# Four written orders of work in an attention loop, written anew

**Trace summary.** How to read it: one execution, slowest core, us unless ns; L and a number is a source line. 1 busy time by engine, 2 the same in 40 slices (tenths; PEclk the granted TensorE clock), 3 DMA queues, 4 the chain that set the end, 5 groups by cost and what they waited for, 6 DMA issues and landing times. The chain is left out here.

```text
span 918.0 us, 25978 instructions
## 1 busy us (share of the span) xinstructions
PE 844.5 (92%) x9488; PEld 622.6 (68%) x9488; DVE 680.6 (74%) x2475; ACT 629.9 (69%) x1190; POOL 677.8 (74%) x607
## 2 busy tenths in 40 slices
PE   4789999999999999999999999988688999998985
PEld 2257777777767777776776777776556777776642
DVE  7678788987988898898798889778654555544447
ACT  3578889898888888889888888877423344443405
POOL 8566566589879968977986996893664777777756
PEclk9799999999999999999999999999899999999998
DMA  5697798755433445435443344400524444444148
GB/s 156 148 284 227 236 245 237 204 121 137 112 88 101 126 103 135 112 77 118 134 117 89 99 114 103 128 32 13 162 78 149 131 121 135 115 136 124 45 183 300
DMA packets 103263, 125.60 MB, mean 137 GB/s; under 512 B 21870, under 2 KB 64445, under 8 KB 102240
## 3 DMA queue, kind: packets, MB, share of 16 engines
q1 hardware_dynamic: 94400, 108.53, 43.0%
q0 software_dynamic: 8736, 15.41, 5.3%
HBM read 32.96 MB, written 41.25 MB: 81 GB/s over the span
## 5 line engine op out<-in xcount | busy, mean ns | idle before, releaser
L2255 POOL TENSOR_TENSOR PL<-PF,PH 128x1280 f16<-128x1280 f32 x121 | 318.0, 2628 | 85.6 <-ACT PH L1588 85.0
L1820 DVE CUSTOM_DVE_ANT_0 JUNK<-PS,M 128x256 f16<-128x256 f32 (+3 forms) x512 | 224.3, 485 | 37.0 <-PE PS L1214 35.3
L1582 ACT ACTIVATE PF<-PS 128x512 f32<-128x512 f32 (+1 forms) x384 | 190.4, 521 | 74.6 <-PE PS L1247 68.7
L2297 POOL DMA_INDIRECT y_rows<-BIG,Q x145 | 140.9, 972 | 54.2 <-issue 34.1
L1588 ACT ACTIVATE PH<-PF 128x1280 f16<-128x1280 f32 x128 | 162.3, 1268 | 4.4 <-PE PS L1266 3.5
L2288 POOL DMA_INDIRECT xe_rows<-PAY,DEST x128 | 130.2, 1017 | 42.0 <-issue 28.3
L1240 PE MATMUL PS<-Q,K 128*128 128x128 f16 (+3 forms) x512 | 153.1, 300 | 1.7 <-ACT PF L1582 0.9
L1264 PE MATMUL PS<-VH,PH 128*128 128x65 f16 x1280 | 137.0, 194 | 11.1 <-DVE Y L1860 5.5
L1265 PE MATMUL PS<-VL,PH 128*128 128x64 f16 x1280 | 137.1, 194 | 0.0
L1266 PE MATMUL PS<-VH,PL 128*128 128x65 f16 x1280 | 137.1, 193 | 0.0
L1264 PEld LDWEIGHTS PS<-VH,PH 128*128 128x128 f16 x1280 | 118.7, 97 | 22.0 <-issue 11.0
(11 more groups left out here) (259 smaller groups left out, 2038.7 us busy)
## 6 DMA issues: line engine op xcount, KB each, us to landing
K<-KH SPq DMA_DIRECT2D x128, 128.0 KB, 2.3
Q<-QH SPq DMA_DIRECT2D x128, 128.0 KB, 2.6
xe_rows<-PAY SPq DMA_DIRECT2D x20, 520.0 KB, 4.2
Q<-xe_rows SPq DMA_DIRECT2D x29, 325.0 KB, 3.0
K<-KL SPq DMA_DIRECT2D x64, 128.0 KB, 2.3
Q<-QL SPq DMA_DIRECT2D x64, 128.0 KB, 2.5
y_rows<-PAY SPq DMA_DIRECT2D x16, 512.0 KB, 4.9
K<-in_L_ffn_w_dram SPq DMA_DIRECT2D x96, 64.0 KB, 2.0
```

The source lines that it names most:

```text
L1582: e.activation(PF[:, n % PBUF, c0:c0 + width], PS[:, k, 0:width], ACT.Exp).then_inc(s["c_exp"], 1)
L1820: e.tensor_tensor_reduce(JUNK[:, n_ttr % 2, 0:width], PS[:, base + ab, c0:c0 + width], M0[:, 512 - width:512], 1.0, -3e38, ALU.add, ALU.ma ...
L2255: e.tensor_tensor(PL[:, n % PBUF, :], PF[:, n % PBUF, :], PH[:, n % PBUF, :], ALU.subtract).then_inc(s["c_lp"], 1)
L2297: e.indirect_dma_start(out=y4[:, :], out_offset=bass.IndirectOffsetOnAxis(ap=XE[:, x_ % 6, k, 128:129].bitcast(I32), axis=0), in_=OUT[:, x ...
```

**Old kernel.**

| what | value |
|---|---|
| time, median of 3 runs | 922.72 us (920.67 to 924.03) |
| the profiled execution: time, span | 919.76 us, 918.0 us |
| mean granted TensorE clock | 0.982 |
| TensorE (PE) busy | 844.5 us, 92% |
| weight loads (PEld) | 622.6 us, 68% |
| VectorE (DVE) | 680.6 us, 74% |
| GpSimd (POOL) | 677.8 us, 74% |
| ScalarE (ACT) | 629.9 us, 69% |

**Task.**

```python
def attention(x):                      # x: 8 x 512 x 128, H = 16, D = 64
    q, k, v = heads(x @ Wq), heads(x @ Wk), heads(x @ Wv)
    k, v = concat([k, null_k]), concat([v, null_v])
    att = einsum('bhtd,bhsd->bhts', q, k) * exp(logit_scale) / sqrt(64)
    w = softmax(where(causal_and_null, att, min))
    return merge(einsum('bhts,bhsd->bhtd', w, v)) @ Wo

def ffn(x):                            # N = 4096 tokens
    w, idx = gate(x, wg)               # softmax, best 4 of 8 groups, top 4 of 32, renormalized
    # each (token, expert) gets a place in its expert's 640 rows; what comes later is dropped
    xe = rows_of(x, idx)               # 32 x 640 x 128
    out = (silu(xe @ w1) * (xe @ w3)) @ w2 * weight
    return scatter_add(out) + (silu(x @ sw1) * (x @ sw3)) @ sw2

x = layernorm(x + attention(x))
x = layernorm(x + ffn(x))
```

**Patch.** The four lists are written anew. Each turn keeps its steps of attention (scores, probabilities, values, maxima, projections), at other places in the turn; steps that found nothing to do in their turn are gone. Over four turns `slow` stands 20 times before and after, `scatter` 6 times before and after, and `place` 24 times before and 23 after, spread otherwise. A batch's X is loaded at 21 turns ahead of its first head (24 before) and its null scores come at 6 ahead (5 before), and the pause ahead of the turned row maxima is 10 clocks (11 before). The bookkeeping of the banks' releases in `max_pair`, `proj_qk` and `proj_v` gets another form, and `pair` may name its banks, which no list does.

```diff
--- before.py
+++ after.py
@@ -39,13 +39,13 @@
 HOLD = 4
 KQ_AT = (-11, -10, -10, -9)
 V_AT = (-1, 0)
-X_AT = (-24, -18, -5)
+X_AT = (-21, -18, -6)
 NULL_AT = 21
 
 LATE = LM
 
 FIRST = 3
-NGP = 11
+NGP = 10
 
 
 ND = 3
@@ -65,26 +65,23 @@
          (("pair", 0), ("project qk",), ("max", 0, 0), ("high qk",), ("pair", 2), ("max", 1, 0), ("copy qk",),
           ("place",), ("place",), ("place",), ("max", 0, 2), ("project v",), ("copy v",), ("place",)))
 
-ORDER = (("max", 1, 2), ("take y",), ("project qk",), ("slow",), ("scatter",), ("take y",), ("copy v",), ("take y",),
-         ("place",), ("high p",), ("place",), ("high qk",), ("scores", 0), ("low p",), ("scores", 1), ("place",),
-         ("pair", 1), ("max", 0, 1), ("copy qk",), ("max", 1, 1), ("slow",), ("slow",), ("place",), ("values", 3),
-         ("slow",), ("scatter",), ("scores", 2), ("place",), ("values", 0, 1, 2), ("slow",), ("place",),
-         ("project v",))
-ORDER2 = (("high p",), ("scores", 0), ("project v",), ("take y",), ("place",), ("take y",), ("scores", 1),
-         ("place",), ("pair", 0), ("max", 0, 2), ("project qk",), ("slow",), ("slow",), ("take y",), ("slow",),
-         ("pair", 2), ("slow",), ("max", 1, 0), ("place",), ("max", 0, 0), ("place",), ("place",), ("low p",),
-         ("copy v",), ("place",), ("slow",), ("scatter",), ("scores", 2), ("values", 0, 1, 2), ("values", 3),
-         ("high qk",), ("copy qk",))
-ORDER3 = (("scatter",), ("scores", 1), ("pair", 1), ("take y",), ("place",), ("take y",), ("high p",), ("slow",),
-         ("place",), ("slow",), ("take y",), ("project qk",), ("high qk",), ("slow",), ("project v",), ("max", 1, 1),
-         ("low p",), ("max", 0, 1), ("place",), ("scatter",), ("scores", 0), ("slow",), ("place",), ("scores", 2),
-         ("values", 3), ("place",), ("max", 1, 2), ("place",), ("copy qk",), ("values", 0, 1, 2), ("copy v",),
-         ("slow",))
-ORDER4 = (("take y",), ("place",), ("pair", 0), ("slow",), ("scores", 2), ("scores", 0), ("place",), ("high p",),
-         ("copy v",), ("take y",), ("project v",), ("project qk",), ("max", 1, 0), ("place",), ("slow",),
-         ("high qk",), ("take y",), ("slow",), ("scatter",), ("values", 0, 1, 2), ("place",), ("max", 0, 0),
-         ("pair", 2), ("low p",), ("slow",), ("slow",), ("scores", 1), ("values", 3), ("place",), ("copy qk",),
-         ("place",), ("max", 0, 2))
+ORDER = (("take y",), ("high qk",), ("max", 1, 2), ("high p",), ("take y",), ("slow",), ("copy qk",), ("project qk",),
+         ("take y",), ("place",), ("copy v",), ("scores", 1), ("scores", 0), ("place",), ("place",), ("pair", 1),
+         ("low p",), ("max", 0, 1), ("max", 1, 1), ("slow",), ("place",), ("place",), ("slow",), ("scatter",),
+         ("scores", 2), ("values", 3), ("values", 0, 1, 2), ("slow",), ("slow",), ("project v",), ("place",))
+ORDER2 = (("take y",), ("high p",), ("scores", 0), ("take y",), ("slow",), ("scores", 1), ("place",), ("pair", 0),
+          ("place",), ("take y",), ("max", 0, 0), ("project qk",), ("place",), ("slow",), ("max", 1, 0), ("copy v",),
+          ("low p",), ("high qk",), ("slow",), ("slow",), ("scores", 2), ("scatter",), ("slow",), ("slow",),
+          ("values", 0, 1, 2), ("place",), ("place",), ("project v",), ("copy qk",), ("values", 3))
+ORDER3 = (("high p",), ("scores", 1), ("copy v",), ("slow",), ("pair", 1), ("take y",), ("place",), ("take y",),
+          ("project v",), ("slow",), ("take y",), ("slow",), ("scores", 2), ("project qk",), ("place",), ("low p",),
+          ("high qk",), ("place",), ("scores", 0), ("max", 1, 1), ("values", 0, 1, 2), ("max", 0, 1), ("scatter",),
+          ("place",), ("place",), ("slow",), ("values", 3), ("copy qk",))
+ORDER4 = (("scores", 2), ("slow",), ("take y",), ("place",), ("slow",), ("high p",), ("take y",), ("pair", 0),
+          ("place",), ("scores", 0), ("take y",), ("project qk",), ("slow",), ("place",), ("project v",), ("scatter",),
+          ("low p",), ("scatter",), ("scatter",), ("max", 1, 0), ("values", 0, 1, 2), ("high qk",), ("slow",),
+          ("max", 0, 0), ("copy v",), ("place",), ("slow",), ("copy qk",), ("place",), ("scores", 1), ("pair", 2),
+          ("values", 3), ("place",), ("place",), ("max", 0, 2))
 
 
 MAX_TILES = (((3, 0),), ((2, 0), (0, 384)))
@@ -220,6 +217,7 @@
         k = pj_use % 2
         pj_use += 1
         step("project qk", u, kind, pp, k, pj_free[k])
+        pj_free[k] = None
         mark("pj", u, kind, pp, by="c_pj")
         hold[u, kind, pp] = k
 
@@ -270,19 +269,20 @@
 
     mx_free, mx_base = {0: (("wqT", 0),), 1: (("wqT", 1),)}, {}
 
-    def max_pair(n, part, early):
-
-
-        base = mx_base[n, part] = 0 if early and len(mx_base) % 2 else 2
-        store = mx_free if base else st_free
-        step("max pair", n, part, base, store.pop(0) + store.pop(1))
+    def max_pair(n, part, base):
+
+
+        mx_base[n, part] = base
+        store = {0: st_free, 2: mx_free, 5: pj_free}[base]
+        step("max pair", n, part, base, store[0] + store[1])
         mark("mx_pe", n, part, by="c_mx")
+        store[0] = store[1] = None
 
     def max_bank(n, part):
         base = mx_base[n // 2 * 2, part]
         step("max", n, part, base)
         mark("mx", n, part, by="c_ttr", n=2 if part else 1)
-        (mx_free if base else st_free)[n % 2] = (("mx", n, part),)
+        {0: st_free, 2: mx_free, 5: pj_free}[base][n % 2] = (("mx", n, part),)
 
     def row_max(u):
         step("max all", u)
@@ -716,11 +716,12 @@
                 if ("yc", 4 * NB - 1, 0) not in marks:
                     next(last)
                 values(ms - 2, args)
-            elif name in ("pair", "max") and args[-1] == 2 and (ms + LM) % 4 < 2:
+            elif name in ("pair", "max") and args[name == "max"] == 2 and (ms + LM) % 4 < 2:
 
                 continue
             elif name == "pair" and mlive:
-                max_pair((ms + LM) // 2 * 2, *args, ms < 0)
+                part, *base = args
+                max_pair((ms + LM) // 2 * 2, part, *(base or [0 if ms < 0 and len(mx_base) % 2 else 2]))
             elif name == "max" and mlive:
                 max_bank((ms + LM) // 2 * 2 + args[0], args[1])
             elif name == "values" and vlive:
```

**Predicted.** TensorE was taken to set the pace, with only its 20.8 us of loop idle time recoverable; about 3.5 + 2.5 + 1.5 - 1.5 = 6 us less gave 922.7 - 6 = 916.7 us, predicted as 917 us, 80% between 907 and 928.

**Effect.** Change in run time: +2.9%.

The changed kernel takes 949.92 us (median of 9 runs, 941.37 to 952.09) against 921.47 us for the kernel before in the same comparison (10 runs): a ratio of 1.0293, with a 95% interval of 1.0264 to 1.0322. It is slower by about 28 us. The profiled execution took 952.05 us.

What follows compares the result with a forecast made beforehand.

Steps and rivals of the forecast that it cites:

- a new order removes no instruction: Loop, 60 to 640 us: TensorE's matmuls still need their 559 us; only 20.8 us of idle time can be given back.
- the division stands 10 to 17 steps ahead of the products with V: Fourth turn: last "take y" 10 to 17 steps before "values", formerly 3; most of Y's 3.9 us goes, about 3.5 us.
- the high parts of the probabilities come earlier: "high p" moves up in three of four turns, taking about half of PH's 5.1 us wait, about 2.5 us.
- the side work's output gives 1 to 2 us: Side work with BIG (copied output heads, 5.1 us wait) is only dealt out otherwise: 1 to 2 us less.
- Q's move by DMA waits 1 to 2 us longer: "high qk" moves down in the fourth turn, "pair" keeps its place: DMA wait may grow by 1 to 2 us.
- The strongest way to the other side: Loop: "high p" ahead of exponentials delays busy ScalarE; four waits grow by half (8 us), 931 us; slower overall 0.22.

**Why the prediction was wrong.**

The forecast was 917 us with a range of 907 to 928 us; measured were 949.92 us, 28 us above the kernel before and not 6 us below it.

**The main cause.** The routing's small VectorE operations now run while GpSimd subtracts the low part of the probabilities, and they wait for its end. The products for the places take 19.5 us instead of 6.2 us, the cast of the expert numbers 14.2 us instead of 1.6 us and the product of the weights 13.7 us instead of 1.6 us, 38.0 us more together, while VectorE's busy time grows from 680.6 to 716.5 us. With the cast written as a reduction, the weights' product on ScalarE and the places' products reading one of their two inputs from PSUM, and all orders as in the changed kernel, VectorE was busy 679.9 us and the kernel took 922.95 us (1.0021 of the kernel before, 1.0002 to 1.0040). In the other direction, 16 added sums with two SBUF inputs, of which six were held up by a subtraction and took up to 1.88 us each, made the kernel before 21.5 us slower, where 16 reductions at the same places took 0.15 us each and left it at 922.41 us. The Trainium skill, "SBUF — State Buffer", section "Who interferes with whom", says that VectorE and GpSimd share a pair of SBUF ports, which whichever issues first holds for its whole instruction; that a VectorE instruction with two SBUF inputs contends with a GpSimd instruction that reads SBUF, and so can a copy, a cast or a tensor_scalar in a mode that uses both ports; and that tensor_reduce never does. The trace agrees on which operations wait and until when: the five held-up casts took 2.67 to 2.69 us and ended about 0.04 us after a subtraction. It does not show the order of issue plainly: by the recorded starts each of these five subtractions began 24 to 46 ns after the cast that waited for it, right behind an earlier subtraction.

**The step that failed: that a new order removes no instruction, so that all it can change is the 20.8 us of TensorE's idle time in the loop.** It took the durations of the trace before as fixed. The instructions were the same, but a VectorE operation of 0.17 us is 2.6 us long when the order puts it beside GpSimd's subtraction. The trace of before had the evidence: the operation that joins the row maxima (MM), 0.16 us long at its shortest, took up to 2.30 us there, with a mean of 633 ns, and seven of its eight long ones end with such a subtraction.

**The step that the division stands 10 to 17 steps ahead of the products with V, so that most of TensorE's 3.9 us of waiting for it go.** The distances were right, the wait went the other way, from 3.9 to 25.9 us in the loop. The distance in the list says nothing of time when a routing step just ahead of the division lasts 2.6 us. Even with the three routing steps free the wait was 3.3 us, so the step failed without the hold-up too. Moving two entries of routing work behind the division did not help either: the wait fell to 9.5 us, a wait of TensorE for the row maxima of 12.4 us took its place, and the kernel took 953.5 us. The weights' product then came free, but the cast was still held up (15.7 us in all), and so was another operation of the routing (12.8 us in all after 1.6 us).

**The steps that the high parts of the probabilities come earlier, which halves their wait of 5.1 us, and that the side work's output gives 1 to 2 us.** Both waits vanished from TensorE's list, more than forecast, but the held-up operations hid what that is worth. With them free, waits of 8.5 us for the exponentials and of 4.6 us for Q's move by DMA stood in the loop, TensorE was busy 558.1 us of the 580 us from 60 to 640 us after 559.2 us before, and the time was 2 us above the kernel before. So no gain of 6 us came. What the orders alone are worth stays open, as the edits that freed the operations have a price of their own: a wait of 4.8 us for the exponentials stood in both other runs with the weights' product on ScalarE, against 0.6 us or less in the runs that had the new orders and left it on VectorE, and 2.7 us of waiting came from the PSUM bank that is given back later.

**The step that Q's move by DMA waits 1 to 2 us longer.** With the held-up operations it was 2.7 us after 3.2 us; without them it was 4.6 us. This is the size that was forecast, but no run shows that the order is its cause: with the old orders and the added operations it was 4.4 and 3.9 us.

**The strongest way to the other side, ScalarE held up by an early high part, 931 us.** The side was right, the way was not, and its price was too small by 19 us. ScalarE was not what ran late: its busy time rose by 2.6 us only, and freeing VectorE brought the time back although ScalarE got the weights' product as more work.

**What the lost time costs.** VectorE's busy time and the kernel's time went together, both against the kernel before: +14 us of busy time gave +10 us (cast and weights freed), +23 us gave +18 us (cast freed), +21 us gave +19 us (weights freed), +36 us gave +28 us (all held up), +36 us gave +32 us (two entries moved), and +18 us gave +22 us in the kernel before with the added sums. Between 0.7 and 1.2 us of the kernel are lost for each us of busy time more. One part is the TensorE clock: behind an idle time of 2.21 us the granted clock was 0.50, the lower of its two levels (1.2 GHz), for some three us, once in each of five batches. Its mean was 0.969 over the run against 0.982, and TensorE's busy time was 10.9 us longer for the same matmuls. With the weights' product alone freed, these five stretches were gone.

**What to carry to other kernels.**

Where GpSimd works for long stretches on SBUF, the durations of small VectorE operations belong to the order in which they stand and cannot be taken over from the trace of another order. Look in the profile for small operations whose longest duration is many times their shortest and ends with a GpSimd instruction. Here three ways out worked: one of two inputs read from PSUM, a reduction over an axis of length 1 in place of a cast, or another engine. A single SBUF input alone is not enough, as the cast and a tensor_scalar had one and were held up. All the small operations near such a stretch have to be looked at, since freeing or moving one brought another beside the subtraction. In this loop, with VectorE busy 85% of it and TensorE idle 3.6%, neither of the two places that were tried in the turn had room for 2.6 us.

**What the runs showed of the hardware.**

- A VectorE sum of two 128x4 pieces from SBUF took 0.16 us free and up to 1.88 us beside GpSimd's subtraction; a tensor_reduce of one such piece took 0.15 us (0.151 to 0.154) in all 16 places, seven of them inside a subtraction.
- A cast of 128x16 numbers from uint32 to float32 with a single input was held up for 2.69 us, and a tensor_scalar of 128x16 for 2.60 us. The same cast as a tensor_reduce took 0.155 us.
- A VectorE product of 128x128 with both inputs in SBUF took up to 2.38 us beside the subtraction; with one of the two in PSUM it took at most 0.29 us, also inside a subtraction.
- An idle time of TensorE of 2.21 us in an otherwise busy stretch was followed within 1 us by the half clock, which lasted from about 355 to 358 us.
